# A state-space scan with its u in PSUM and its product with C on GpSimd, and two PSUM banks for the chains beside it

**Trace summary.** How to read it: one execution, slowest core, us unless ns; L and a number is a source line. 1 busy time by engine, 2 the same in 40 slices (tenths; PEclk the granted TensorE clock), 3 DMA queues, 4 the chain that set the end, 5 groups by cost and what they waited for, 6 DMA issues and landing times.

```text
span 5421.5 us, 51112 instructions
## 1 busy us (share of the span) xinstructions
PE 4075.6 (75%) x17452; PEld 2104.1 (39%) x17452; DVE 4487.1 (83%) x5708; ACT 2362.2 (44%) x4341; POOL 601.0 (11%) x523
## 2 busy tenths in 40 slices
PE   3355677887877778787777878787787877788687
PEld 2122334344443434334343444434344443434253
DVE  5497979989898988989798898989889897998732
ACT  1333453544545344454544445453544445344332
POOL 0010201111010111101011110101111010111000
PEclk8677888888988888898888889888888988888787
DMA  1575666656666656656665566666566666656701
GB/s 51 128 159 124 152 154 141 145 139 162 144 153 151 145 140 143 157 143 154 151 148 138 138 162 144 153 151 145 141 145 160 144 151 153 145 136 159 162 8 39
DMA packets 241417, 753.21 MB, mean 139 GB/s; under 512 B 37650, under 2 KB 132659, under 8 KB 171524
## 3 DMA queue, kind: packets, MB, share of 16 engines
q1 hardware_dynamic: 241156, 749.95, 58.6%
HBM read 647.30 MB, written 101.71 MB: 138 GB/s over the span
## 4 chain that ended last, share of the span: by engine, by line
DVE 39%; PE 32%; ACT 8%; DMA 7%; issue 6%; SPq 4%; POOL 3%; ACTq 0%; DVEq 0%; POOLq 0%
DVE state L1385 12%; PE m L921 6%; DVE state L1380 5%; DVE state L1389 5%; PE m L947 5%; DMA state<-dtx_scratch 4%; DVE mt L1477 3%; DVE front L1325 2%; SPq L523 2%; PE y L1011 2%; PE m L958 2%; DMA decay<-dt_scratch 2%; PE y L1001 2%; POOL front L577 2%; DVE front L1210 1%
## 5 line engine op out<-in xcount | busy, mean ns | idle before, releaser
L1385 DVE TENSOR_TENSOR_SCAN state<-decay,state 128x2048 f32<-128x2048 f32 x256 | 1132.1, 4422 | 13.4 <-ACT decay L753 10.3
L753 ACT ACTIVATE decay<-decay,a_neg 128x511 f32<-128x511 f32 x1024 | 686.5, 715 | 324.9 <-DMA decay<-dt_scratch 324.5
L1380 DVE TENSOR_TENSOR state<-state,bc 128x2048 f32<-128x2048 f32 x256 | 585.3, 2286 | 128.0 <-DMA state<-dtx_scratch 128.0
L921 PE MATMUL m<-w_gu,hats_m 128*128 128x480 f32 (+1 forms) x1536 | 646.7, 567 | 8.1 <-ACT hats_m L647 6.0
L577 POOL TENSOR_TENSOR front<-front,hsc_m 128x704 f32<-128x704 f32 x128 | 360.4, 2816 | 2474.1 <-DVE front L1212 1852.1
L1389 DVE TENSOR_TENSOR state<-state,bc 128x2048 f32<-128x2048 f32 x256 | 585.2, 2286 | 2.5
L947 PE MATMUL m<-w_dn,front 128*128 128x256 f32 (+1 forms) x1536 | 469.3, 456 | 70.8 <-ACT front L689 70.8
L1001 PE MATMUL y<-state,sel 128*32 128x512 f32 x2048 | 316.6, 694 | 190.9 <-DVE state L1389 190.7
L921 PEld LDWEIGHTS m<-w_gu,hats_m 128*128 128x128 f32 x1536 | 289.5, 192 | 321.7 <-issue 286.8
L947 PEld LDWEIGHTS m<-w_dn,front 128*128 128x128 f32 (+1 forms) x1536 | 326.5, 225 | 221.9 <-ACT front L689 113.0
L670 ACT ACTIVATE front<-m 128x240 f32<-128x240 f32 (+1 forms) x384 | 138.8, 365 | 378.9 <-PE m L921 355.4
(11 more groups left out here) (259 smaller groups left out, 7745.9 us busy)
## 6 DMA issues: line engine op xcount, KB each, us to landing
decay<-dt_scratch SPq DMA_DIRECT2D x256, 1024.0 KB, 7.3
state<-dtx_scratch SPq DMA_DIRECT2D x256, 1024.0 KB, 11.6
qk_scratch<-shared SPq DMA_DIRECT2D x64, 384.0 KB, 3.1
shared<-qk_scratch SPq DMA_DIRECT2D x384, 64.0 KB
kh<-qk_scratch SPq DMA_DIRECT2D x384, 64.0 KB
xs_scratch<-front SPq DMA_DIRECT2D x16, 1024.0 KB, 5.8
dt_scratch<-front SPq DMA_DIRECT2D x256, 64.0 KB, 1.7
dtx_scratch<-hats_m SPq DMA_DIRECT2D x256, 64.0 KB, 1.7
```

The source lines that it names most:

```text
L753: ins = eng.activation(d, d, ACT.Exp, scale=a_neg[:, g:g + 1])
L921: mm = eng.matmul(f.bank(f"gu{t}{p}")[:, 0:2 * width], f.norm.hat_t[:, k, t * P:(t + 1) * P], w_gu[:, k, 2 * lo:2 * (lo + width)], start=( ...
L1380: eng.tensor_tensor(st.rearrange("p (j l) -> p j l", j=WIDE), st.rearrange("p (j l) -> p j l", j=WIDE), bc[:, 0:1, :].to_broadcast([P, WID ...
L1385: eng.tensor_tensor_scan(st, decay[:, n % ND, h * WIDE * L:(h + 1) * WIDE * L], st, 0.0, ALU.mult, ALU.add).then_inc(scan_dve.sem, scan_dv ...
```

**Timings so far.**

| | before |
|---|---|
| time, median of 3 | 5418.1 us |
| profiled execution: time / span | 5423.28 us / 5421.5 us |
| granted TensorE clock, mean | 0.839 |
| VectorE busy | 4487.1 us (83%) |
| TensorE matmuls busy | 4075.6 us (75%) |
| ScalarE busy | 2362.2 us (44%) |
| GpSimd busy | 601.0 us (11%) |
| chain that ended last | VectorE 39%, TensorE 32%, ScalarE 8%, DMA 7%, issue 6%, GpSimd 3% |

**Task.**

```python
def block_scan(h):                       # second block of six, on a layernormed input
    x, z = split(h @ W_in)               # 512 channels each
    x = silu(causal_conv(x) + conv_b)
    dt_low, Bm, Cm = split(x @ W_x)      # 16, 16 and 16 columns
    dt = softplus(dt_low @ W_dt + b_dt)
    # for every channel d and state s, over time t:
    #   u = dt * x * B ;  s_t = exp(dt * A) * s_(t-1) + u ;  y = sum_s s_t * C
    return ((y + x * D) * silu(z)) @ W_out

x = x + 0.5 * fp4_ffn(layernorm(x))      # y = down(silu(gate) * up), operands quantised to FP4 in blocks of 16
x = x + block_scan(layernorm(x))
x = x + 0.5 * fp4_ffn(layernorm(x))
x = x + 0.5 * lora_moe(layernorm(x))
x = x + attention(layernorm(x))          # 16 heads of 16, causal, with ALiBi
x = x + 0.5 * lora_moe(layernorm(x))
```

**Change tried.** The scan works on halves of a round (`PARTS = 2`, 128 x 1024 each). Its u goes to a PSUM tensor of two banks instead of back into `state`, and the scan reads u from there and writes `state`. The product with C is taken from VectorE to GpSimd; each half waits there until VectorE has done the u of the half that follows (the last one: the last scan). The sum on TensorE waits for GpSimd. The two banks come from `MB`, which goes from three to two, and from `PT`, which is gone; the attention scores turn over two banks instead of three, and other users of `PT` use `PU`, `PD` or `PG`. The pace tables, and so the fixed orders of all engines, are new.

```diff
-PARTS = 1
+PARTS = 2
...
-        MB = [pb(f"m{n}") for n in range(3)]
+        MB = [pb(f"m{n}") for n in range(2)]
         Y = pb("y")
-        PG, PU, PT, PD = [pb(n) for n in ("pg", "pu", "pt_", "pd")]
-        RB = [PG, PU, PT, PD]
+        u = ctx.enter_context(nc.psum_tensor("u", [P, WIDE * L], F32))
+        PG, PU, PD = [pb(n) for n in ("pg", "pu", "pd")]
+        RB = [PG, PU, PD, Y]
...
-        PERIOD = 299.05
-        FRONT_PACE = (8.4, 10.3, 26.7, 30.6, 42.5, 54.7, 55.1, 63.3, 65.9, 75.1, 79.9, 81, 91.4, 107.1, 107.8, 111.9, 130.9, 136.1,
...
+        PERIOD = 298.94
+        FRONT_PACE = (2.8, 5.6, 20.9, 31.3, 41.1, 54.7, 55.1, 57.3, 62.6, 82.7, 84.7, 87.1, 94.6, 98.1, 105.9, 112, 117.8, 118.3,
...
-        att_bank = {n: RB[k % 3] for k, n in enumerate(att_events)}
+        att_bank = {n: (PG, PU)[k % 2] for k, n in enumerate(att_events)}
...
# GpSimd
             def scan(i):
-                yield from ()
+                for r in range(ROUNDS):
+                    n = ROUNDS * i + r
+                    for h in range(PARTS):
+                        yield ROUND_AT(r) + (9.0 * h + 9.0) / PARTS
+                        st = state[:, n % NU, h * WIDE * L:(h + 1) * WIDE * L].rearrange("p (j l) -> p j l", j=WIDE)
+                        if r == 0 and h == 0:
+                            eng.wait_ge(bc_loaded, 32 * (i + 1))
+                        m = r * PARTS + h + 1
+                        eng.wait_ge(scan_dve.sem, scan_dve.after(i, f"u{m // PARTS}{m % PARTS}" if m < ROUNDS * PARTS else f"scan{r}{h}"))
+                        eng.tensor_tensor(st, st, bc[:, 1:2, :].to_broadcast([P, WIDE, L]), ALU.mult
+                                          ).then_inc(scan_pool.sem, scan_pool.step(f"c{r}{h}"))
...
# TensorE
-                    if m == 3:
-                        eng.wait_ge(head_dve.sem, head_dve.after(i, "tap03"))
-                    project(m, MB[(2 + m) % 3])
+                    if m >= 2:
+                        eng.wait_ge(head_dve.sem, head_dve.after(i, f"tap{m - 2}3"))
+                    project(m, MB[m % 2])
...
-                    eng.wait_ge(scan_dve.sem, scan_dve.after(i, f"c{r}{PARTS - 1}"))
+                    eng.wait_ge(scan_pool.sem, scan_pool.after(i, f"c{r}{PARTS - 1}"))
...
-                    before = att_events.index(event) - 3
+                    before = att_events.index(event) - 2
...
# VectorE
-                        eng.tensor_tensor(st.rearrange("p (j l) -> p j l", j=WIDE), st.rearrange("p (j l) -> p j l", j=WIDE),
+                        if n or h:
+                            m = (n * PARTS + h - 1) // PARTS
+                            eng.wait_ge(scan_dve.sem, scan_dve.after(m // ROUNDS, f"scan{m % ROUNDS}{(h - 1) % PARTS}"))
+                        eng.tensor_tensor(u[:, :].rearrange("p (j l) -> p j l", j=WIDE), st.rearrange("p (j l) -> p j l", j=WIDE),
                                           bc[:, 0:1, :].to_broadcast([P, WIDE, L]), ALU.mult).then_inc(scan_dve.sem, scan_dve.step(f"u{r}{h}"))
...
-                        eng.tensor_tensor_scan(st, decay[:, n % ND, h * WIDE * L:(h + 1) * WIDE * L], st, 0.0, ALU.mult, ALU.add
+                        eng.tensor_tensor_scan(st, decay[:, n % ND, h * WIDE * L:(h + 1) * WIDE * L], u[:, :], 0.0, ALU.mult, ALU.add
                                                ).then_inc(scan_dve.sem, scan_dve.step(f"scan{r}{h}"))
-                        yield ROUND_AT(r) + (9.0 * h + 6.8) / PARTS
-                        eng.wait_ge(scan_dve.sem, scan_dve.after(i, f"scan{r}{h}"))
-                        eng.tensor_tensor(st.rearrange("p (j l) -> p j l", j=WIDE), st.rearrange("p (j l) -> p j l", j=WIDE),
-                                          bc[:, 1:2, :].to_broadcast([P, WIDE, L]), ALU.mult).then_inc(scan_dve.sem, scan_dve.step(f"c{r}{h}"))
```

More of the change, by code:

```diff
@@ L302, in build @@
         scan_dve = Steps(sem("scan_dve"), [n for r in range(ROUNDS)
-                                           for n in ([f"gate{r // Q - 1}"] if r >= Q and r % Q == 1 else []) + [f"{n}{r}{h}" for h in range(PARTS) for n in ("u", "scan", "c")]]
+                                           for n in ([f"gate{r // Q - 1}"] if r >= Q and r % Q == 1 else []) + [f"{n}{r}{h}" for h in range(PARTS) for n in ("u", "scan")]]
                          + [f"gate{C - 1}"])
+        scan_pool = Steps(sem("scan_pool"), [f"c{r}{h}" for r in range(ROUNDS) for h in range(PARTS)])
         CONVW = lambda tap, c: vec[:, tap * C + c:tap * C + c + 1]
@@ L342, in build @@
         HEAD_US, SCAN_US = 60, ROUND_AT(ROUNDS) + 26
-        PERIOD = 299.05
-        FRONT_PACE = (8.4, 10.3, 26.7, 30.6, 42.5, 54.7, 55.1, 63.3, 65.9, 75.1, 79.9, 81, 91.4, 107.1, 107.8, 111.9, 130.9, 136.1,
[L346 to L353, removed]
+        PERIOD = 298.94
+        FRONT_PACE = (2.8, 5.6, 20.9, 31.3, 41.1, 54.7, 55.1, 57.3, 62.6, 82.7, 84.7, 87.1, 94.6, 98.1, 105.9, 112, 117.8, 118.3,
+                      139.7, 148.3, 152.4, 170.9, 174.1, 186, 197.2, 207.7, 211.6, 215.4, 221.4, 223, 225.8, 234.2, 239.5, 253.7,
+                      265.5, 270.3, 274.5, 283.4, 293.2, 293.9)
+        SCAN_PACE = (273.6, 295.5, 309.3, 323.5, 333.5, 339.5, 340.3, 353, 361.4, 363.4, 383.7, 383.8, 395.6, 414.9, 417.5, 424.8,
+                     430.4, 432.8, 444.3, 444.3, 451.2, 451.5, 466.3, 476.4, 482.2, 492.2, 504.2, 509.2, 513.7, 514, 541, 547.1,
+                     558.8, 559.3, 567.4, 567.8, 569.2, 575, 612.5, 613.1)
+        BACK_PACE = (705.5, 710.4, 713.1, 730.7, 732, 741.8, 744.9, 747.4, 754.9, 772.7, 783, 804.7, 817, 817.5, 817.9, 824,
+                     835.9, 836.7, 837.5, 849, 856.4, 861, 866.6, 882.2, 888.9, 890.3, 892.8, 917.2, 918.6, 919.7, 921.4, 926.6,
+                     953.6, 954.3, 955.8, 979.6, 1003.8, 1010.4, 1013.5, 1034.9)
         def GROUP_AT(k):
@@ L466, in scan @@
                 if i:
-                    eng.wait_ge(scan_dve.sem, scan_dve.after(i - 1, f"c{ROUNDS - 1}{PARTS - 1}"))
+                    eng.wait_ge(scan_pool.sem, scan_pool.after(i - 1, f"c{ROUNDS - 1}{PARTS - 1}"))
                 eng.wait_ge(bc_saved, 16 * (i + 1))
@@ L701, in head @@
                     eng.wait_ge(head_pe.sem, head_pe.after(i, f"in{m}"))
-                    eng.activation(xs[:, m, :], MB[(2 + m) % 3][:, :], ACT.Identity, bias=CONVB(m), scale=CONVW(3, m)
+                    eng.activation(xs[:, m, :], MB[m % 2][:, :], ACT.Identity, bias=CONVB(m), scale=CONVW(3, m)
                                    ).then_inc(head_act.sem, head_act.step(f"conv{m}"))
@@ L719, in head @@
                         eng.wait_ge(dt_saved[c % 2], 64 * (2 * i + 1))
-                    eng.activation(dt[:, c % 2, :], MB[(1 + c) % 3][:, :], ACT.Abs).then_inc(head_act.sem, head_act.step(f"abs{c}"))
+                    eng.activation(dt[:, c % 2, :], MB[(1 + c) % 2][:, :], ACT.Abs).then_inc(head_act.sem, head_act.step(f"abs{c}"))
                     eng.wait_ge(head_act.sem, head_act.after(i, f"abs{c}"))
@@ L741, in head @@
                         eng.wait_ge(head_dve.sem, head_dve.after(i, f"siluz{m - 2}"))
-                    eng.activation(mth[:, m % 2, :], MB[(2 + m) % 3][:, :], ACT.Tanh).then_inc(head_act.sem, head_act.step(f"tanhz{m}"))
+                    eng.activation(mth[:, m % 2, :], MB[(1 + m) % 2][:, :], ACT.Tanh).then_inc(head_act.sem, head_act.step(f"tanhz{m}"))
             def scan(i):
@@ L764, in lora @@
                 yield 9
-                evac_hat(lora_act, r, lora_pe, nr.hat_t, (PT, PD))
+                evac_hat(lora_act, r, lora_pe, nr.hat_t, (PU, PD))
                 yield 12
@@ L770, in lora @@
                 eng.wait_ge(lora_pe.sem, lora_pe.after(r, "gm"))
-                eng.activation(gm_t, PT[0:E * R + 1, :], ACT.Copy).then_inc(lora_act.sem, lora_act.step("gm"))
+                eng.activation(gm_t, PU[0:E * R + 1, :], ACT.Copy).then_inc(lora_act.sem, lora_act.step("gm"))
                 for b in range(2):
@@ L780, in attention @@
                 yield 9
-                evac_hat(att_act, r, att_pe, nr.hat_t, (PT, PD))
+                evac_hat(att_act, r, att_pe, nr.hat_t, (PU, PD))
                 for n in range(4):
@@ L837, in attention @@
                     eng.wait_ge(att_pe.sem, att_pe.after(r, f"o{2 * b + 1}"))
-                    eng.activation(xx[:, r % NX, 2 * b:2 * b + 2, :], (PT, PD)[b][:, :].rearrange("p (t d) -> p t d", t=2), ACT.Copy
+                    eng.activation(xx[:, r % NX, 2 * b:2 * b + 2, :], (PD, PG)[b][:, :].rearrange("p (t d) -> p t d", t=2), ACT.Copy
                                    ).then_inc(att_act.sem, att_act.step(f"res{b}"))
@@ L976, in head @@
                         eng.wait_ge(head_act.sem, head_act.after(i, "pj"))
-                    if c >= 3:
-                        eng.wait_ge(head_dve.sem, head_dve.after(i, f"dt{c - 3}"))
-                    eng.matmul(MB[(1 + c) % 3][:, :], w_dt[:, c * P:(c + 1) * P], pj[0:RK + 1, :], start=True, stop=True
+                    if c >= 2:
```

(28 more changed lines are left out.)

**Effect.** The edit saved 4.5% of the run time.

| | before | after |
|---|---|---|
| time, median (lowest to highest) | 5418.5 us (5417.48 to 5425.87) | 5177.8 us (5168.74 to 5186.02) |
| ratio | | 0.9553 (95% interval 0.953 to 0.9575) |
| span of the profiled execution | 5421.5 us | 5183.1 us |
| VectorE busy | 4487.1 us | 4052.1 us |
| TensorE matmuls busy | 4075.6 us | 4011.8 us |

The kernel is 240.7 us faster, 4.5%. VectorE is busy 435.0 us less and, since the span is 238.4 us shorter, idle 196.6 us more. TensorE's share of the chain that ended last is now 34%, VectorE's 32%.

The account below looks back on a forecast made before the run. The prediction took VectorE to bound the steady part, TensorE close behind. From 5418 us it took 260 for VectorE's relief and 60 for the rescaling, and added 190 for lost banks: about 5290 us, range 5130 to 5450.

Parts of the forecast that it names:

- VectorE bounds the kernel where the change acts: Steady part: VectorE is busy 277.1 us of a 315.8 us period, with TensorE's matmuls close behind at 249.7 us.
- VectorE loses 510 us: VectorE: 585 us of products with C leave, some 75 us return as extra instructions; net 510 us, 32 us a period.
- The scan with u in PSUM leaves GpSimd free: GpSimd beside VectorE's scan: with u in PSUM the product runs beside the scan, not after it.
- A half product takes 2.0 us: GpSimd's product with C: about 2.0 us each, scaled from 1.39 us for 704 elements; 512 of them about 1035 us.
- The rescaling gives 60 us back: Rescaling beside scans: of TensorE's 144 us wait for it, some 60 us come back.
- The fear that the rescaling would stand behind products: GpSimd's queue: rescaling loses some time behind products that wait for the next u; no separate size given.
- Half of VectorE's time reaches the end, because TensorE bounds the period next: End of the kernel: of VectorE's 510 us half, 260 us, is gained, because TensorE bounds the period next.
- The banks cost 190 us: FFN tiles with MB on two banks and score chain on two: 1.5 us for each of 128 tiles, 190 us.
- The other side, two banks that make the chains run in series, 5520 us: TensorE, ScalarE, VectorE chains: tiles lose 4 us each, GpSimd's queue holds up norms and rescaling; about 5520 us; slower 0.25.

**Why the prediction was right on the direction and too low on the gain.**

The forecast was 5290 us, range 5130 to 5450; measured were 5177.8 us, inside the range. The direction was right, the gain is 240.7 us where 128 were forecast.

**The main cause.** The kernel is faster because the product with C runs on GpSimd at the same time as the scan on VectorE, and it can do so because the scan reads u from PSUM. With the product back on VectorE and all else as in the changed kernel it took 5631.3 us, 454 us more; the order there is the one made for the moved product, which can be a part of this. With the product on GpSimd but u in SBUF it took 5801.6 us, 624 us more. Both are slower than the kernel before, so with these two banks and in this order neither part gives the gain without the other. The offload with u in SBUF, three banks and an order of its own wasn't tried. The order of instructions matters as much: in the old one the changed kernel took 6666.0 us, while the new order alone made the old kernel slower, from 5424.0 to 5666.9 us. So the new order, or another that fits, is a condition of the gain and by itself not its source.

**VectorE bounds the kernel where the change acts: right.** VectorE was busy 274.6 of 311.7 us in a period and is busy 247.6 of 294.6 us now: 27 us less work, 17 us less time. With the product back on it, VectorE was busy 577.6 us more and the kernel took 454 us more.

**VectorE loses 510 us: somewhat too much.** It was 435.0 us. The extra instructions cost 99.4 us (scans 36.0, u 63.4), not 75. Part of the rest came from a thing that the prediction left out: where a GpSimd product starts first, VectorE's next instruction with two SBUF operands waits for it. The first quantising step of the FFN rose from 151.9 to 181.3 us, with an unchanged median of 0.89 us; one of these instructions started 0.13 us behind a product and took 2.96 us. The last 21 us are spread over small groups and not taken apart.

**The scan with u in PSUM leaves GpSimd free: right.** The product took 2.35 us in the median beside scans of 2.28 us, and 4.33 us in the median when the scan read u from SBUF and so had two SBUF operands. The Trainium skill says in "SBUF — State Buffer", under "Who interferes with whom", that a VectorE instruction with two SBUF inputs contends with a GpSimd instruction that reads SBUF, that whichever is issued first has the port pair that the two share for its whole instruction, and that a VectorE instruction with at most one SBUF input, outside the modes that use two ports for one tensor, does not contend. The trace agrees with that rule in both directions: 2.35 against 4.33 us for GpSimd, 0.89 against 2.96 us for VectorE.

**A half product takes 2.0 us: too short.** It took 2.34 us at the least, because a row of 704 elements at 1.39 us was scaled by length (1.97 ns an element; the product took 2.29). What the longer product costs in time, no run shows.

**The rescaling gives 60 us back: right in kind.** TensorE's wait for it fell from 144.4 to 58.9 us, 85.5 us less, and the mean of one rescaling from 2816 to 1502 ns. How much of that wait is time of the kernel was not isolated: with the product back on VectorE and u in PSUM the wait was 119.3 us. The fear that the rescaling would stand behind products mostly didn't come true in the new order: in 113 of 128 cases GpSimd was idle ahead of it and waited for VectorE's quantising.

**Half of VectorE's time reaches the end, because TensorE bounds the period next: this is the step that failed.** With order, banks and halves held the same, VectorE's 577.6 us between product on VectorE and product on GpSimd were 454 us of time, 79%, not 50%. The half had no measured number behind it. TensorE did not stand in the way as a floor of 250 us a period: that was its busy time in one period of 315.8 us, and neither engine fills the new period of 294.6 us (VectorE 247.6, TensorE's matmuls 240.6). With the product on GpSimd instead of VectorE, TensorE's matmuls took 251.2 us less (4263.0 to 4011.8), and its wait for VectorE's read of an FFN bank 217.0 us less (308.6 to 91.6). The granted clock was 0.886 instead of 0.835 there, and 0.839 in the kernel before. That the higher clock made the matmuls shorter is likely but not shown alone: at nearly the same clock the kernel before had 4075.6 us of matmuls (0.839) and the kernel with the product back on VectorE 4263.0 us (0.835). A busy time that was measured with gaps is not a floor: the same matmuls took between 4011.8 and 4550.1 us in these runs.

**The banks cost 190 us: mis-sized, and not a term of its own.** The 1.5 us for each of the 128 FFN tiles had no measured number behind it. In the old order two banks for FFN and head and two for the scores cost the kernel before 431 us (5847.3 against 5415.9), 3.4 us a tile, while TensorE's wait ahead of the gate and up products for VectorE's read of the bank rose from 2.1 to 309.5 us. In the new order everything but the offload (two banks, halves, u in PSUM, the order) came to 215 us (5631.3 against 5415.9), near the 190 by luck, as it bundles more than banks: the new order alone, with three banks, already came to 243 us. Nor is the price of the banks apart from VectorE's relief: with the same two banks and the same order, the wait for VectorE's read of them was 308.6 us with the product in VectorE's order and 91.6 us without. What the banks alone cost in the new order wasn't measured.

**The other side, two banks that make the chains run in series, 5520 us.** Its 4 us a tile are 512 us, which with 260 and 60 us off would make 5610 and not 5520. It did not come about, though the 3.4 us a tile of the old order are nearer to its 4 than to the 1.5.

**The order had no term at all.** The prediction took the order as given, yet it is worth 1488 us on the changed kernel. 733 us of it hang on one edge: in the old order the u of the next half could come late (in one place 13.6 us after the scan had ended), the product waited for it, and TensorE stood at the sum. With each product waiting for its own scan alone, the changed kernel in the old order took 5932.6 us.

**What to carry to other kernels.**

Before work goes from VectorE to GpSimd, count the SBUF operands of what VectorE does meanwhile: with two, the two engines take turns and the offload can lose time; here one operand moved to PSUM made the same offload pay, in an order made for it. Price the moved work together with the fixed order of each engine: a product that waits for a later instruction of another engine holds everything queued behind its consumer, and the waits view (who waits for the moved instruction, and for how long) shows it at once. Test a new order alone on the old kernel before crediting it. And a bank is held until its slowest reader has come: what two banks cost in place of three depends on what stands ahead of that read in the reader's order (308.6 or 91.6 us of wait here).

**What was not expected of the hardware.**

The two engines hold each other up in both directions, and VectorE's loss is of the same order as GpSimd's: with u in SBUF VectorE was busy 520 us more (4572.0 against 4052.1 us), 249 of them in u and 195 in the scan, and GpSimd 701 us more (2270.2 against 1569.0 us). Writing u to PSUM costs VectorE next to nothing: u took 1.23 us in the median there and 1.22 us when it was written to SBUF.

TensorE's granted clock went with how steadily TensorE was busy: as a mean over the span it was 0.779 in the changed kernel in the old order, where matmuls were busy 68% of the span (4550.1 us), and 0.886 in the new order, where they were busy 77% (4011.8 us). Which of the two drives the other, these runs don't separate.

The Trainium skill warns in "Perfetto Trace Analysis", under "Optimizing Scalar/DVE Operations", that offloading between GpSimd and VectorE might not help because they share a read port. Here the offload gave 454 us with u in PSUM (5631.3 to 5177.8 us); with the product on GpSimd and u in SBUF the kernel took 5801.6 us, longer than with the product on VectorE and u in PSUM.
